# One order of steps for every engine replaced by four tables, one for each engine

## What was changed

SCHEDULE and the functions that made it are gone. Four tables name the steps of TensorE, ScalarE, VectorE and GpSimd, each in an order of its own; a word such as `turn1.9` is step, layer and number. The turn of a tile is two steps now: an even number does the eight whole chunks, the odd number after it the last two. PSUM slots rotate by TensorE's table, and the semaphore counts are worked out from the tables. The waits, the instructions and the buffers are otherwise as before. In TensorE's table the products k of layer 2 stand behind scores of tiles 11 and 12 of layer 1, m behind those of tiles 14 and 15; the list before had k behind scores of tiles 7 to 10 and m behind those of tiles 11 to 14.

```diff
@@ -85,116 +85,110 @@
...
+TENSOR_ORDER = """
+ctx0.0 marks0.0 k0.0 k0.1 m0.0 k0.2 m0.1 k0.3 m0.2 m0.3 m0.4 m0.5 m0.6 m0.7 v0.0 scores0.0 v0.1 w0.0 scores0.1 v0.2
+v0.3 scores0.2 w0.1 w0.2 w0.3 turn0.0 scores0.3 w0.4 w0.5 w0.6 w0.7 scores0.4 turn0.1 turn0.2 vw0.0 vw0.1 scores0.5
+turn0.3 vw0.2 vw0.4 vw0.3 scores0.6 turn0.4 turn0.5 turn0.6 turn0.7 scores0.7 turn0.8 turn0.9 out0.0 out0.1 out0.2
+scores0.8 out0.3 turn0.10 out0.4 scores0.9 out0.5 turn0.11 turn0.12 turn0.13 out0.6 ctx1.0 scores0.10 turn0.14 out0.7
+turn0.15 turn0.16 scores0.11 turn0.17 k1.0 out0.8 out0.9 newx0.0 scores0.12 out0.10 turn0.18 turn0.19 out0.11
+scores0.13 turn0.20 turn0.21 out0.12 out0.13 out0.14 scores0.14 turn0.22 turn0.23 out0.15 turn0.24 scores0.15 sums1.0
+out0.16 out0.17 out0.18 scores1.0 turn0.25 turn0.26 turn0.27 out0.19 out0.20 scores1.1 turn0.28 newx0.1 out0.21
+out0.22 turn0.29 scores1.2 turn0.30 v1.0 out0.23 scores1.3 turn0.31 turn1.0 turn1.1 out0.24 out0.25 sums1.1 scores1.4
...
+scores1.12 o1.3 turn1.17 k2.2 k2.3 scores1.13 turn1.18 turn1.19 o1.4 o1.5 turn1.20 proj1.1 scores1.14 turn1.21
+turn1.22 turn1.23 m2.0 m2.1 o1.6 m2.2 m2.3 scores1.15 m2.4 m2.5 o1.7 turn1.24 turn1.25 m2.6 m2.7 o1.8 v2.0 scores2.0
+w2.0 v2.1 turn1.26 w2.1 scores2.1 turn1.27 w2.2 w2.3 turn1.28 proj1.2 scores2.2 turn1.29 turn1.30 v2.2 v2.3 scores2.3
+turn1.31 turn2.0 o1.9 w2.4 w2.5 scores2.4 turn2.1 turn2.2 o1.10 w2.6 w2.7 scores2.5 turn2.3 turn2.4 turn2.5 o1.11
+turn2.6 proj1.3 scores2.6 turn2.7 vw2.0 out2.0 out2.1 vw2.1 scores2.7 ctx3.0 out2.2 out2.3 scores2.8 turn2.8 turn2.9
...
+turn3.18 out3.12 turn3.19 out3.13 out3.14 out3.15 scores3.14 turn3.20 turn3.21 out3.16 turn3.22 final3.0 out3.17
+out3.18 out3.19 scores3.15 turn3.23 turn3.24 out3.20 turn3.25 turn3.26 out3.21 out3.22 out3.23 turn3.27 turn3.28
+turn3.29 out3.24 out3.25 turn3.30 turn3.31 out3.26 out3.27 final3.1 final3.2 out3.28 out3.29 final3.3 out3.30 final3.4
+final3.5 out3.31 final3.6 final3.7
+"""
+SCALAR_ORDER = """
...
+VECTOR_ORDER = """
...
+shift1.9 sum1.8 shift1.10 sum1.9 shift1.11 sum1.10 k2.0 k2.1 shift1.12 sum1.11 k2.2 k2.3 shift1.13 sum1.12 residual1.1
+shift1.14 m2.0 m2.1 m2.2 m2.3 m2.4 m2.5 shift1.15 m2.6 m2.7 sum1.13 sum1.14 shift2.0 sum1.15 shift2.1 residual1.2
+sum2.0 shift2.2 sum2.1 shift2.3 sum2.2 shift2.4 sum2.3 shift2.5 sum2.4 residual1.3 shift2.6 sum2.5 shift2.7 ctx3.0
...
+def steps(table):
+
+    for word in table.split():
+        name = word.rstrip("0123456789.wkqvo") if word[0:5] == "split" else word.rstrip("0123456789.")
+        l, n = word[len(name):].split(".")
+        yield (name, int(l), int(n) if name != "split" else (n[0:2], int(n[2:])))
+
+
+TENSOR, SCALAR, VECTOR, GPSIMD = (list(steps(table)) for table in (TENSOR_ORDER, SCALAR_ORDER, VECTOR_ORDER, GPSIMD_ORDER))
 
 COUNT = {}
-for done in SCHEDULE:
-    COUNT[done[0]] = COUNT.get(done[0], 0) + 1
-    COUNT[done] = COUNT[done[0]]
+for order in (SCALAR, VECTOR):
+    for done in order:
+        if done not in COUNT:
+            COUNT[done] = 1 + len([other for other in COUNT if other[0] == done[0]])
 
 
...
-SLOTS = {"ctx": 1, "k": 1, "m": 1, "v": 1, "w": 1, "vw": 1, "turn": 2, "newx": 1, "proj": 1, "sums": 1, "final": 1}
-BANKS = {"ctx": (2,), "k": (2,), "m": (2,), "v": (2,), "w": (2,), "vw": (2,), "turn": (2, 1), "newx": (1,), "proj": (1,),
-         "sums": (1,), "final": (1,)}
-FREED_BY_DVE = [("ctx", l) for l in range(LAYERS)] + [(name, l) for name in ("k", "m") for l in range(LAYERS) if l != NORMED]
+BANKS = {"ctx": 2, "k": 2, "m": 2, "v": 2, "w": 2, "vw": 2, "turn": 2, "newx": 1, "proj": 1, "sums": 1, "final": 1}
 BANK, BEFORE, FULL, BY_ACT, BY_DVE, LAST_USE = {}, {}, {}, {}, {}, {}
 free_banks = [0, 3, 5]
-full = by_act = by_dve = 0
-for step in SCHEDULE:
+for step in TENSOR:
     if step[0] == "scores" and 0 in free_banks:
         free_banks.remove(0)
-    if step[0] == "newx" and step[1] != NORMED - 1:
-        continue
-    for i in range(SLOTS.get(step[0], 0)):
-        key = (*step, i)
+    if step[0] in BANKS:
+        key = (*step, 0)
         BANK[key] = free_banks.pop(0)
         free_banks.append(BANK[key])
         BEFORE[key] = LAST_USE.get(BANK[key])
         LAST_USE[BANK[key]] = key
-        full += 1 if step[0] in ("k", "v") and step[1] == NORMED else BANKS[step[0]][i]
-        FULL[key] = full
-        if step[0] != "proj" and not (step[0] == "final" and step[2] % 2):
-            by_act += 1
-            BY_ACT[key] = by_act
-        if step[0:2] in FREED_BY_DVE or step[0] == "final" and step[2] % 2:
-            by_dve += 1
-            BY_DVE[key] = by_dve
+        one = step[0] in ("k", "v") and step[1] == NORMED or step[0] == "turn" and step[2] % 2
+        FULL[key] = max(FULL.values(), default=0) + (1 if one else BANKS[step[0]])
+for step in SCALAR:
+    if (*step, 0) in BANK:
+        BY_ACT[*step, 0] = len(BY_ACT) + 1
+for step in VECTOR:
+    if (*step, 0) in BANK:
+        BY_DVE[*step, 0] = len(BY_DVE) + 1
 
 
...
-        def run(does):
-            for name, l, n in SCHEDULE:
-                if name in does:
-                    does[name](l, n)
+        def run(order, does):
+            for name, l, n in order:
+                does[name](l, n)
...
-            def turn(l, t):
-                pe.wait_ge(s_prob, l * TILES + t + 1)
-                bank = take("turn", l, t, 0)
-                for c, (at, rows) in enumerate(chunks(l)[0:8]):
-                    mm = nc.tensor.transpose(ps[:, bank + c // 4, c % 4 * P:(c % 4 + 1) * P],
+            def turn(l, n):
+
+                t, end = divmod(n, 2)
+                if not end:
+                    pe.wait_ge(s_prob, l * TILES + t + 1)
+                bank = take("turn", l, n)
+                for c, (at, rows) in enumerate(chunks(l)[8:] if end else chunks(l)[0:8]):
+                    mm = nc.tensor.transpose(ps[0:rows, bank + c // 4, c % 4 * P:(c % 4 + 1) * P],
                                              prob[:, t % RING, at:at + rows], ident_sb)
-                    if c % 4 == 3:
+                    if c % 4 == 3 or c == 1 and end:
                         mm.then_inc(s_full, 1)
-                bank = take("turn", l, t, 1)
-                for i, (at, rows) in enumerate(chunks(l)[8:10]):
-                    mm = nc.tensor.transpose(ps[0:rows, bank, i * P:(i + 1) * P], prob[:, t % RING, at:at + rows], ident_sb)
-                mm.then_inc(s_full, 1)
 
...
-            def keep_pT(l, t):
+            def keep_pT(l, n):
+                t, end = divmod(n, 2)
                 b, j = t // TPB, t % TPB
                 to = pT[:, b % 2, :, j * P:(j + 1) * P]
-                bank = slot_banks("turn", l, t, 0)
-                for i in range(2):
-                    act.wait_ge(s_full, FULL["turn", l, t, 0] - 1 + i)
-                    last = nc.scalar.copy(to[:, 4 * i:4 * i + 4], ps[:, bank + i].rearrange("p (c n) -> p c n", n=P))
-                last.then_inc(s_act, 1)
-                bank = slot_banks("turn", l, t, 1)
-                act.wait_ge(s_full, FULL["turn", l, t, 1])
+                bank = slot_banks("turn", l, n)
+                if not end:
+                    for i in range(2):
+                        act.wait_ge(s_full, FULL["turn", l, n, 0] - 1 + i)
+                        last = nc.scalar.copy(to[:, 4 * i:4 * i + 4], ps[:, bank + i].rearrange("p (c n) -> p c n", n=P))
+                    last.then_inc(s_act, 1)
+                    return
+                act.wait_ge(s_full, FULL["turn", l, n, 0])
```

More of the change, by code:

```diff
@@ L85, in out_parts @@
     return list(zip(at, at[1:]))
[L88 to L115, removed]
@@ L118 @@
[L118 to L135, removed]
@@ L138 @@
-LAST = LAYERS - 1
[L141 to L171, removed]
@@ L174, in step_of @@
[L174 to L189, removed]
@@ L190 @@
-SCHEDULE = FIRST
-for at_tile in range(-3, LAYERS * TILES + 1):
-    SCHEDULE = SCHEDULE + step_of(at_tile)
+LAST = LAYERS - 1
+TENSOR_ORDER = """
[3 more added lines that the diff above has]
+scores0.8 out0.3 turn0.10 out0.4 scores0.9 out0.5 turn0.11 turn0.12 turn0.13 out0.6 ctx1.0 scores0.10 turn0.14 out0.7
@@ new lines @@
+turn0.15 turn0.16 scores0.11 turn0.17 k1.0 out0.8 out0.9 newx0.0 scores0.12 out0.10 turn0.18 turn0.19 out0.11
+scores0.13 turn0.20 turn0.21 out0.12 out0.13 out0.14 scores0.14 turn0.22 turn0.23 out0.15 turn0.24 scores0.15 sums1.0
+out0.16 out0.17 out0.18 scores1.0 turn0.25 turn0.26 turn0.27 out0.19 out0.20 scores1.1 turn0.28 newx0.1 out0.21
+out0.22 turn0.29 scores1.2 turn0.30 v1.0 out0.23 scores1.3 turn0.31 turn1.0 turn1.1 out0.24 out0.25 sums1.1 scores1.4
+out0.26 out0.27 out0.28 scores1.5 turn1.2 turn1.3 out0.29 ctx2.0 turn1.4 scores1.6 out0.30 turn1.5 turn1.6 out0.31
@@ new lines @@
+turn1.7 turn1.8 vw1.0 scores1.7 o1.0 newx0.2 sums1.2 turn1.9 scores1.8 o1.1 o1.2 turn1.10 proj1.0 scores1.9 turn1.11
+vw1.1 vw1.2 turn1.12 vw1.3 scores1.10 turn1.13 newx0.3 turn1.14 sums1.3 scores1.11 turn1.15 turn1.16 k2.0 k2.1
```

(117 more changed lines are left out.)

## The computation

```python
# layers 0, 2, 3 (a bias on the scores of marked context tokens, by masks on the query rows)
q = x @ Wq; k = ctx @ Wk; v = ctx @ Wv            # 1024 = 16 heads x 64
scores = q k^T / sqrt(64)                          # per head, 512 x 77, marked tokens biased
x = softmax(scores) v @ Wo + bo + x
# layer 1: 16 heads of 8, 4 key/value heads
x = softmax(rmsnorm(x) wq k^T / sqrt(8)) v @ wo + x
```

## Baseline

| | |
|---|---|
| median of three executions | 460.92 us (459.89 to 461.26) |
| profiled execution, its own time | 458.66 us |
| profiled execution, span | 456.9 us |
| TensorE busy | 420.0 us (92%) |
| VectorE busy | 344.5 us (75%) |
| ScalarE busy | 265.1 us (58%) |
| GpSimd busy | 209.8 us (46%) |
| chain that ended last | TensorE 76%, VectorE 15%, ScalarE 5% |
| mean granted TensorE clock | 0.985 |

### Its profile

How to read it: one execution, slowest core, us unless ns; L and a number is a source line. 1 busy time by engine, 2 the same in 40 slices (tenths; PEclk the granted TensorE clock), 3 DMA queues, 4 the chain that set the end, 5 groups by cost and what they waited for, 6 DMA issues and landing times.

```text
span 456.9 us, 6176 instructions
## 1 busy us (share of the span) xinstructions
PE 420.0 (92%) x2408; PEld 306.0 (67%) x2408; DVE 344.5 (75%) x395; ACT 265.1 (58%) x473; POOL 209.8 (46%) x127
## 2 busy tenths in 40 slices
PE   8888799999999999777988989999999999997986
PEld 4776587766656566444756667867786668886874
DVE  5569788989797858987757787899966776977821
ACT  3676576555566665784565865576646666443620
POOL 2373433773567643563513745365613425332420
PEclk9999899999999999998998999999999999998999
DMA  8231000100000001001100000200100000000001
GB/s 259 73 102 59 24 1 0 24 0 0 25 0 1 1 24 48 23 23 47 47 25 22 23 2 0 70 24 24 46 1 0 1 0 1 1 13 11 14 23 34
DMA packets 8660, 12.79 MB, mean 28 GB/s; under 512 B 926, under 2 KB 3435, under 8 KB 8632
## 3 DMA queue, kind: packets, MB, share of 16 engines
q1 hardware_dynamic: 8456, 12.02, 8.9%
q10 hardware_dynamic: 176, 0.39, 0.3%
HBM read 11.35 MB, written 1.05 MB: 27 GB/s over the span
## 4 chain that ended last, share of the span: by engine, by line
PE 76%; DVE 15%; ACT 5%; issue 1%; DMA 1%; POOL 1%; SPq 0%; DVEq 0%; POOLq 0%
PE ps L596 19%; PE ps L647 19%; PE ps L603 10%; PE ps L484 9%; DVE prob L897 6%; DVE mx L890 5%; PE ps L575 4%; PE ps L522 2%; PE ps L609 2%; PE ps L625 2%; PE ps L541 2%; ACT pT L737 2%; PE ps L510 2%; DVE tot L904 1%; DMA w_sb<-in_w 1%
## 5 line engine op out<-in xcount | busy, mean ns | idle before, releaser
L997 POOL TENSOR_TENSOR prob<-prob,rec 128x1232 f32<-128x1232 f32 x64 | 144.1, 2252 | 151.0 <-DVE rec L906 151.0
L647 PE MATMUL ps<-pT,vw 128*128 128x512 f32 (+3 forms) x320 | 117.9, 490 | 1.9 <-DVE xT L916 1.9
L737 ACT COPY pT<-ps 128x512 f32<-128x512 f32 x128 | 68.9, 589 | 72.1 <-PE ps L603 71.8
L890 DVE TENSOR_REDUCE mx<-ps 128x16 f32<-128x1232 f32 x64 | 91.9, 1436 | 9.7 <-PE ps L575 8.0
L897 DVE TENSOR_TENSOR prob<-ps,mx 128x1232 f32<-128x1232 f32 x64 | 92.3, 1442 | 6.7 <-PE ps L484 0.5
L904 DVE TENSOR_REDUCE tot<-prob 128x16 f32<-128x1232 f32 x64 | 91.2, 1426 | 0.0
L596 PE MATMUL ps<-m_hi,xT_hi 128*128 128x512 f32 x144 | 61.9, 430 | 12.4 <-DVE prob L897 10.4
L756 ACT ACTIVATE prob<-prob 128x1232 f32<-128x1232 f32 x48 | 59.4, 1237 | 21.4 <-DVE prob L897 21.0
L603 PE MATMUL ps<-vectors_sb,prob 128*128 128x128 f32 x512 | 69.0, 279 | 0.0
L941 POOL TENSOR_TENSOR w_lo<-w_sb,w_hi 128x512 fp32r<-128x512 f32 (+1 forms) x30 | 37.8, 1261 | 65.8 <-ACT w_hi L681 65.8
L647 PEld LDWEIGHTS ps<-pT,vw 128*128 128x128 f32 (+1 forms) x320 | 54.8, 190 | 19.2 <-issue 16.1
(11 more groups left out here) (111 smaller groups left out, 534.6 us busy)
## 6 DMA issues: line engine op xcount, KB each, us to landing
w_sb<-in_w SPq DMA_DIRECT2D x36, 256.0 KB, 2.6
xT<-in_x SPq DMA_DIRECT2D x4, 256.0 KB, 5.5
out_x<-out_sb SPq DMA_DIRECT2D x8, 128.0 KB, 1.8
ctx_sb<-in_ctx ACTq DMA_DIRECT2D x1, 308.0 KB
...
idx_sb<-in_idx SPq DMA_DIRECT2D x1, 4.8 KB
```

What stands on the lines that cost most here:

```text
L647: mm = nc.tensor.matmul(ps[:, OUT_BANK, 0:tiles * P], vw[0:rows, b, c], pT[0:rows, b % 2, c, j * P:(j + tiles) * P], start=(c == 0), stop= ...
L737: last = nc.scalar.copy(to[:, 4 * i:4 * i + 4], ps[:, bank + i].rearrange("p (c n) -> p c n", n=P))
L890: nc.vector.tensor_reduce(mx[:, t % RING], by_heads, AX.X, ALU.max).then_inc(s_max, 1)
L997: nc.gpsimd.tensor_tensor(by_head(prob[:, t % RING]), by_head(prob[:, t % RING]), rec[:, t % RING].unsqueeze(2).to_broadcast([P, HEADS, KE ...
```

## Measured

The kernel now needs 7.4% less time.

The changed kernel takes 426.62 us (median of four executions, 426.47 to 426.70), the kernel before 461.03 us (four executions, 459.89 to 461.26). The ratio is 0.9258, with a 95% interval of 0.9242 to 0.9274: 7.4% faster, 34.4 us.

The account below looks back on a forecast made before the run. TensorE was taken to bound the kernel, with about 37 us of idle time to win. Gains of 9 us from waits, about 2 at the end and about 1 from the clock, less some 3, gave 9 us net: 452 us, range 443 to 462.

Parts of the forecast that it names:

- half of TensorE's waits for VectorE would go: At TensorE's waits for VectorE's shift (15.7 us) and low half of m (2.9 us): half gone, 9 us.
- the clock would give back 1 us: In the stretches where TensorE waits, with a clock of 0.96: about 1 us won.
- new waits behind a burst of m products would take back 3 us: Layer 2's m in a burst of eight costs VectorE 6.3 us beside its tiles; new waits take back some 3 us.
- TensorE bounds the kernel and only its idle time can be won: Whole kernel: TensorE busy 420.0 of 456.9 us; about 37 us idle, and the lower clock after gaps, can be won.
- VectorE's shift stood behind steps that weren't urgent: Where VectorE is as loaded as TensorE, as at 180 to 220 us: shift stands behind a residual, k or m.
- the end would give 2 us: From 410 us, where TensorE idles 8.2 of 47 us: finals no longer ahead of outputs, about 2 us won.
- the strongest argument against the change: Layer 1's middle tiles: the burst of m holds back a sum, GpSimd and a turn; slower by over 0.3%, chance 0.18.
- The 465 us given for that case: Time if TensorE waits at fixed places for some 12 us more than is won: about 465 us.

## Looking back

### Why the prediction was wrong

Forecast were 452 us, with a range of 443 to 462; measured were 426.6 us. The direction was right and the size was off by nearly a factor of four: 9 us forecast, 34.4 us measured. The steps that failed are three terms of the sum: that half of TensorE's waits for VectorE would go (9 us; 16.4 us went), that the clock would give back 1 us (about 6.5 us), and that new waits behind a burst of m products would take back 3 us (they are at most 0.2 us each).

**The main cause.** TensorE had the same instructions in both kernels and stood idle for 36.9 us before and 13.3 us after. The idle time came from the order of steps, in two ways. First, where all engines follow one list, an engine stood at a step whose input wasn't there, while a step that another engine waited for lay ready behind it. The Trainium skill, in "PSUM — Partial Sum Buffer", section "Engine vs sequencer instructions", says that the queues of ScalarE, VectorE and GpSimd are strictly first in, first out; the trace agrees, with VectorE idle for 4.45 us ahead of a residual though finished scores lay there. Such places are 11.8 of the 18.6 us that TensorE waited for VectorE's shift (13 times) and for the low half of m, the product of keys and query weights (once). With VectorE's shift alone moved past residuals and finals these five waits fell to 0.2 us in all (TensorE's idle time by 7.4 us, as one wait of 1.6 us was new and others grew). Second, TensorE's own sequence had too little work between two scores, or put products of m at tiles where VectorE then worked without a pause: the other 6.9 us. These were still there when the shift alone was moved, and most of them went with TensorE's new table.

The runs divide the 34.4 us. Moving VectorE's shift ahead of the residuals and finals, in the old kernel and alone, gave 12.4 us (10 to 15 by its 95% interval). TensorE's new table with the split turns, all other engines still in one list, gave some 11 us more (437.7 us against 448.4 us). Orders of their own for the other three gave the last 11 us (426.6 us). Of these VectorE's is the heavy one: with VectorE's order alone put back to that of the common list the kernel took 442.5 us, 15.9 us more than the changed one; with ScalarE's alone 430.6 us, 4.0 us more. The three parts are sizes along this one path; as the runs overlap in what they mend, another path would divide them otherwise. Within TensorE's table the split turns matter most: with the halves of each turn side by side again, and one list for the other engines, the kernel took 458.1 us, 14.8 us more than with them apart and only 3 us less than the kernel before. What the moved products of k and m are worth by themselves, and what own orders would give on top of TensorE's old sequence, no run shows.

**That TensorE bounds the kernel and only its idle time can be won**: right in the main. 23.6 of 36.9 us of idle time went. But 8.5 us of busy time went as well, for which the forecast had only its 1 us for the clock.

**That VectorE's shift stood behind steps that weren't urgent**: the mechanism was right. The term that was mis-sized is "of 15.7 + 2.9 us I expect half gone, 9 us". Of that 18.6 us 16.4 went: the waits for the shift fell from 15.7 to 2.0 us, that for the low half of m from 2.9 to 0.2 us. "Half" came from no row. The timeline of VectorE before would have told 11.8 us: at five of the fourteen places it had been idle ahead of a residual or final with finished scores in front of it, so that the wait was a matter of order and not of load. For the rest it would have told nothing, as VectorE was busy there or had no scores yet; that part hung on TensorE's sequence. Beyond these, some 7 us of TensorE's short waits went too (first steps, outputs, copies of turns). The sum had only the 2 us at the end of them, although the view of the waits listed them all.

**That the clock would give back 1 us**: mis-sized. TensorE's two levels are 1.2 and 2.4 GHz, so a mean clock of 0.985 over 456.9 us means 13.7 us at the lower level and 6.9 us lost; 0.999 over 424.8 us means 0.4 us lost. So 6.5 us came back by way of the clock, in stretches behind the gaps, and some 2 us more if one takes the 0.981 that most executions of the kernel before had. The other 2 us of busy time aren't broken down; the profile models the ends of matmuls.

**That the end would give 2 us**: right. TensorE idled 8.2 of the last 47 us before and 3.5 of the last 45 us after, 4.7 us less. Of these 2.4 us are the wait for the shift at 413 us, which is counted above, and 2.3 us are left. The end can cost more than that: a single badly placed exp there cost 5.5 us in one of the runs.

**That the burst of eight m products would take back 3 us**: it did not. VectorE still spends 0.8 us on each, and TensorE's waits for low halves of m after are at most 0.2 us each. (Other small waits are new, 3.8 us for copies of turns and of values; they are within the net 7 us above.) The table takes them in the order in which PSUM slots are needed, ahead of the maximum of tile 15, and lets the shift wait instead. With VectorE alone in the common list's order the burst did cost what the strongest argument against the change had feared: one wait of 6.4 us, with TensorE at the lower clock for most of the 10 us behind it, and 442.5 us in all. So the danger was real, and what kept it away was VectorE's own order. The 465 us given for that case don't follow as worded: waits of 12 us more than is won would give 473 us; 465 is about the forecast of 452 with 12 us added. That a tile of layer 1 takes VectorE three passes of about 1.44 us is right, though the rows ahead of the forecast show two of them; the maximum takes 1.44 us as well.
